# Attention and FFN block: the weighted sum in two halves of the queries, and odd rows of maxima in two halves of the keys

**Profile.** One profiled execution on the slowest core, in us unless ns is written; L12 is line 12 of the kernel. 1 busy time (PEld: TensorE's weight loads), 2 busy tenths in 40 slices (PEclk: granted clock), 3 DMA queues, 4 the chain that ended last, 5 costly groups with the idle time before them and its releaser, 6 DMA issues.

```text
span 1027.3 us, 19887 instructions
## 1 busy us (share of the span) xinstructions
PE 984.4 (96%) x5895; PEld 528.1 (51%) x5895; DVE 817.9 (80%) x1023; ACT 677.7 (66%) x1273; POOL 216.4 (21%) x166
## 2 busy tenths in 40 slices
PE   8999999999999999999999999999999999999995
PEld 6877533333333333333333333333342688888884
DVE  4368899999999999999999999999942466666665
ACT  3332677777777777777777777777776445545542
POOL 4754400000000000000000000000001456666643
PEclk9999999999999999999999999999996899999999
DMA  7894213403133032230331304313202222222001
GB/s 268 235 315 172 84 30 51 69 21 53 40 55 52 22 53 48 43 55 22 52 56 38 52 22 67 52 27 61 76 7 67 70 65 83 82 82 75 28 21 42
DMA packets 47730, 72.16 MB, mean 70 GB/s; under 512 B 9808, under 2 KB 21712, under 8 KB 47696
## 3 DMA queue, kind: packets, MB, share of 16 engines
q1 hardware_dynamic: 43184, 67.15, 28.0%
q10 hardware_dynamic: 4512, 4.59, 1.3%
HBM read 45.49 MB, written 25.69 MB: 69 GB/s over the span
## 4 chain that ended last, share of the span: by engine, by line
PE 74%; ACT 13%; DVE 5%; issue 4%; DMA 2%; POOL 1%; SPq 0%; DVEq 0%; POOLq 0%; ACTq 0%
PE ps L613 25%; PE ps L527 24%; ACT probs L824 12%; PE ps L711 8%; PE ps L751 5%; PE ps L553 4%; PE ps L635 2%; PE ps L482 2%; PE ps L560 2%; DMA q_parts<-parts 1%; DVE mx L991 1%; PE ps L643 1%; DVE fused L1168 1%; PE ps L491 1%; DVE x L1127 1%
## 5 line engine op out<-in xcount | busy, mean ns | idle before, releaser
L991 DVE TENSOR_REDUCE mx<-ps 128x1 f32<-128x1024 f32 x512 | 602.3, 1217 | 43.0 <-PE ps L482 42.9
L824 ACT ACTIVATE probs<-ps 128x512 f32<-128x512 f32 x1024 | 529.2, 603 | 155.8 <-PE ps L527 155.8
L482 PE MATMUL ps<-k_stack,q_stack 48*128 48x512 f32 x1024 | 396.4, 467 | 2.2 <-DVE mx L991 2.1
L527 PE MATMUL ps<-q_stack,k_stack 50*128 50x512 f32 x1024 | 377.8, 450 | 19.9 <-ACT probs L824 3.5
L527 PEld LDWEIGHTS ps<-q_stack,k_stack 50*128 50x128 f32 x1024 | 168.9, 185 | 308.7 <-ACT probs L824 278.1
L613 PE MATMUL ps<-probs,v_ones 128*32 128x512 f32 x2048 | 277.1, 613 | 0.7 <-ACT probs L824 0.7
L482 PEld LDWEIGHTS ps<-k_stack,q_stack 48*128 48x128 f32 x1024 | 164.9, 184 | 31.5 <-DVE mx L991 14.1
L1264 POOL COPY v_ones<-v_all 128x512 f32 (+1 forms) x16 | 9.8, 614 | 572.1 <-PE ps L613 572.1
L1168 DVE SCALAR_TENSOR_TENSOR fused<-ps,su_sb,silu 128x512 f32<-128x512 f32 x64 | 47.3, 747 | 69.6 <-ACT silu L901 52.1
L1353 POOL TENSOR_TENSOR f_lo<-fused,f_hi 128x512 fp32r<-128x512 f32 x64 | 84.4, 1320 | 61.8 <-ACT f_hi L906 60.8
L906 ACT ACTIVATE f_hi<-fused 128x512 fp32r<-128x512 f32 x64 | 40.4, 631 | 67.1 <-DVE fused L1168 67.1
(11 more groups left out here) (96 smaller groups left out, 797.7 us busy)
## 6 DMA issues: line engine op xcount, KB each, us to landing
k_stack<-k_parts SPq DMA_DIRECT2D x96, 128.0 KB, 4.5
q_stack<-q_parts SPq DMA_DIRECT2D x192, 64.0 KB, 4.7
q_parts<-parts SPq DMA_DIRECT2D x16, 512.0 KB, 3.6
k_parts<-parts SPq DMA_DIRECT2D x16, 512.0 KB, 3.1
x_raw<-x_cols SPq DMA_DIRECT2D x8, 512.0 KB, 5.7
y_raw<-o_sb SPq DMA_DIRECT2D x128, 32.0 KB
y_in<-y_raw SPq DMA_DIRECT2D x16, 256.0 KB
r_in<-row_rinv SPq DMA_DIRECT2D x16, 256.0 KB
```

The costliest lines, as they stand in the source:

```text
L482: ins = nc.tensor.matmul(mscore[r % 2][:, half * NB:(half + 1) * NB], q_stack[p][at, qc, h, qt * P:(qt + 1) * P], k_stack[p][at, h, half * ...
L527: nc.tensor.matmul(score_bank(n), k_stack[p][at, h, kt * P:(kt + 1) * P], q_stack[p][at, qc, h, :], start=True, stop=True).then_inc(score_ ...
L824: nc.scalar.activation(probs[:, rt % 2, h, :], score_bank(G * rt + h), ACT.Exp, scale=SCALE)\
L991: nc.vector.tensor_reduce(out=mx[:, (r // MPC) % 2, at:at + 1], in_=mscore[r % 2], axis=AX.X, op=ALU.max).then_inc(mscore_free[r % 2], 1)
```

**Timings so far.**

| what | before |
|---|---|
| median of 3 runs | 1019.43 us |
| the profiled execution: time, span | 1029.12 us, 1027.3 us |
| mean granted TensorE clock | 0.986 |
| PE busy | 984.4 us (96%) |
| VectorE (DVE) busy | 817.9 us (80%) |
| ScalarE (ACT) busy | 677.7 us (66%) |
| chain that ended last | PE 74%, ACT 13%, DVE 5%, issue 4% |

**Computes.**

```python
# x: [4, 1024, 256] fp32; 16 heads of 16; FFN 256 -> 1024 -> 256 with int8 weights
q, k, v = heads(x @ wq.T), heads(x @ wk.T), heads(x @ wv.T)
q, k = apply_rope(q, k, sin, cos)
att = softmax(einsum('bhqd,bhkd->bhqk', q, k) / sqrt(16))
y = einsum('bhqk,bhkd->bhqd', att, v).transpose(0, 2, 1, 3).reshape(b, t, c)
x = layernorm(x + y @ wo.T)
ffn = qmatmul(silu(qmatmul(x, w_gate, s_gate)) * qmatmul(x, w_up, s_up), w_down, s_down)
x = layernorm(x + ffn)
```

**Patch.** The four weighted sums of a step are taken first for queries 0 to 255 and, after the third score of the step, for queries 256 to 511. The rows of maxima move by one half-row against the scores, so that a step holds the second half of an even row, the two halves of an odd row and the first half of the next even row; the order of heads in the scores changes so that a score and the half-row beside it still use different row groups. An odd row is handed over and reduced by halves of 512 into `mx_half`, and one more `tensor_tensor` joins the halves of 8 maxima, once in 8 steps.

```diff
@@ -58,7 +58,7 @@
     MPC = G * TPC
     MPG = QC * MPC
     MAX_HEAD = (2, 0, 3, 1)
-    SCORE_HEAD = (2, 0, 1, 3)
+    SCORE_HEAD = (0, 1, 2, 3)
     RING = 3
     EPC = KT * G
     FIRST_T = MPC + 3
@@ -115,6 +115,7 @@
             x_raw = sb_in(raw, "x_raw", [P, 2, KC, CH], fp32)
         probs = sb("probs", [P, 2, G, CH], fp32)
         mx = sb("mx", [P, 2, MPC], fp32)
+        mx_half = sb("mx_half", [P, 2, MPC // 2, 2], fp32)
         mx_parts = sb("mx_parts", [P, P], fp32r)
         mx_rows = sb("mx_rows", [PARTS * MPC, P], fp32)
         o_sb = sb("o_sb", [P, 2, CH], fp32)
@@ -214,7 +215,7 @@
         k_ones = [sem(f"k_ones{p}") for p in range(2)]
         v_ones_done = [sem(f"v_ones_done{p}") for p in range(2)]
         v_ready = sem("v_ready")
-        mscore_full = sem("mscore_full")
+        mscore_full, mhalf_full, mx_joined = sem("mscore_full"), sem("mhalf_full"), sem("mx_joined")
         mscore_free = [sem(f"mscore_free{k}") for k in range(2)]
         mx_step, mx_split, mx_transposed = sem("mx_step"), sem("mx_split"), sem("mx_transposed")
         mx_copied, shift_loaded = sem("mx_copied"), sem("shift_loaded")
@@ -477,13 +478,17 @@
                 p, rg = (r // MPG) % 2, r % MPG
                 qc, qt = rg // MPC, (rg % MPC) // G
                 at, h = max_rows(r)
-                if half == 0:
-                    pe.wait_ge(mscore_free[r % 2], MPG * i + r // 2)
+                if r % 2 == 0 and half == 0:
+                    pe.wait_ge(mscore_free[0], MPG * i + r // 2)
+                if r % 2 == 1 and r > 1:
+                    pe.wait_ge(mscore_free[1], 2 * MPG * i + 2 * (r // 2) + half - 1)
                 ins = nc.tensor.matmul(mscore[r % 2][:, half * NB:(half + 1) * NB],
                                        q_stack[p][at, qc, h, qt * P:(qt + 1) * P],
                                        k_stack[p][at, h, half * NB:(half + 1) * NB],
                                        start=True, stop=True)
-                if half == 1:
+                if r % 2 == 1:
+                    ins.then_inc(mhalf_full, 1)
+                elif half == 1:
                     ins.then_inc(mscore_full, 1)
 
             def transpose_max(c, dst):
@@ -605,25 +610,29 @@
             chunk(7, 1, range(8), 20, (2, 4))
 
 
-            def times_v(t, rt):
+            def times_v(t, rt, part):
 
                 p, kt = (rt // (QC * KT)) % 2, rt % KT
-                pe.wait_ge(exp_done, G * (t + 1))
+                cols = slice(part * CH // 2, (part + 1) * CH // 2)
+                if part == 0:
+                    pe.wait_ge(exp_done, G * (t + 1))
                 for n, h in enumerate(SCORE_HEAD):
-                    ins = nc.tensor.matmul(pv[2 * HD * h:2 * HD * (h + 1), :], v_ones[p][:, kt, h, :],
-                                           probs[:, rt % 2, n, :], start=(kt == 0), stop=(kt == KT - 1),
+                    ins = nc.tensor.matmul(pv[2 * HD * h:2 * HD * (h + 1), cols], v_ones[p][:, kt, h, :],
+                                           probs[:, rt % 2, n, cols], start=(kt == 0 and part == 0), stop=(kt == KT - 1),
                                            skip_group_check=True)
-                ins.then_inc(pv_done, 1)
+                if part == 1:
+                    ins.then_inc(pv_done, 1)
 
             first_scores(0)
+            max_scores(0, FIRST_MAX, 0)
             first_scores(1)
-            max_scores(0, FIRST_MAX, 0)
+            max_scores(0, FIRST_MAX, 1)
             first_scores(2)
-            max_scores(0, FIRST_MAX, 1)
             first_scores(3)
             first_scores(4)
             max_scores(0, FIRST_MAX + 1, 0)
             max_scores(0, FIRST_MAX + 1, 1)
+            max_scores(0, FIRST_MAX + 2, 0)
 
             pe.wait_ge(proj_read[7], START + CHUNKS)
 
@@ -650,21 +659,22 @@
                     if G * (j + 2) // EPC == QC:
 
                         pe.wait_ge(k_ones[1], 1)
-                    r = 2 * j + LEAD
-                    ahead = not (last and r >= 2 * MPG)
-                    if ahead and r % MPC == 0:
-                        p, qc = (r // MPG) % 2, (r // MPC) % QC
-                        if qc == 0:
-                            pe.wait_ge(k_loaded[p], STACK_LOAD * (i + 1 + (r // MPG) // 2))
-                        pe.wait_ge(q_loaded[p][qc], STACK_LOAD * (i + 1 + (r // MPG) // 2))
 
                     def beside(m):
 
                         n = G * (j + 1) + m + 1
                         if not (last and n >= G * STEPS):
                             scores(i, n, last)
-                        if ahead:
-                            max_scores(i, r + m // 2, m % 2)
+
+                        r, half = divmod(2 * (2 * j + LEAD) + 1 + m, 2)
+                        if last and r >= 2 * MPG:
+                            return
+                        if r % MPC == 0 and half == 0:
+                            p, qc = (r // MPG) % 2, (r // MPC) % QC
+                            if qc == 0:
+                                pe.wait_ge(k_loaded[p], STACK_LOAD * (i + 1 + (r // MPG) // 2))
+                            pe.wait_ge(q_loaded[p][qc], STACK_LOAD * (i + 1 + (r // MPG) // 2))
+                        max_scores(i, r, half)
 
                     beside(0)
                     beside(1)
@@ -673,18 +683,19 @@
                     if j % KT == 0:
 
                         pe.wait_ge(pv_free, START + 4 * i + j // KT)
-                    times_v(t, j)
+                    times_v(t, j, 0)
                     if j % KT == 4 and not (last and j == STEPS - 4):
 
                         k = j // KT
                         pe.wait_ge(exp_done, 2 * QC * EPC * i + EPC * k + 21)
                         transpose_max(4 * i + k + 1, turned_bank(k))
                     beside(2)
+                    times_v(t, j, 1)
                     beside(3)
                     if last and j == ATTN0_STEP:
 
                         for k in range(2):
-                            pe.wait_ge(mscore_free[k], GROUPS * MPG // 2)
+                            pe.wait_ge(mscore_free[k], (k + 1) * GROUPS * MPG // 2)
                         pe.wait_ge(wo_split, 2)
                         attn_out(0, attn0_ps)
                     if last and j == X1T0_STEP:
@@ -986,10 +997,17 @@
 
             def row_max(i, r):
 
-                dve.wait_ge(mscore_full, 2 * MPG * i + r + 1)
                 at = MAX_HEAD[r % G] * TPC + (r % MPC) // G
-                nc.vector.tensor_reduce(out=mx[:, (r // MPC) % 2, at:at + 1], in_=mscore[r % 2],
-                                        axis=AX.X, op=ALU.max).then_inc(mscore_free[r % 2], 1)
+                if r % 2 == 0:
+                    dve.wait_ge(mscore_full, MPG * i + r // 2 + 1)
+                    nc.vector.tensor_reduce(out=mx[:, (r // MPC) % 2, at:at + 1], in_=mscore[0],
+                                            axis=AX.X, op=ALU.max).then_inc(mscore_free[0], 1)
+                else:
+                    for half in range(2):
+                        dve.wait_ge(mhalf_full, 2 * (MPG * i + r // 2) + half + 1)
+                        nc.vector.tensor_reduce(out=mx_half[:, (r // MPC) % 2, at, half:half + 1],
+                                                in_=mscore[1][:, half * NB:(half + 1) * NB],
+                                                axis=AX.X, op=ALU.max).then_inc(mscore_free[1], 1)
 
             def mx_halves(rc):
                 return mx[:, rc % 2, :].rearrange("p (half m) -> p half m", half=HALVES)
@@ -997,7 +1015,10 @@
             def split_max_first(c, rc):
 
                 for k in range(2):
-                    dve.wait_ge(mscore_free[k], MPC // 2 * (c + 1))
+                    dve.wait_ge(mscore_free[k], (k + 1) * MPC // 2 * (c + 1))
+                nc.vector.tensor_tensor(mx[:, rc % 2, 0:MPC // 2], mx_half[:, rc % 2, :, 0], mx_half[:, rc % 2, :, 1],
+                                        ALU.max).then_inc(mx_joined, 1)
+                dve.wait_ge(mx_joined, c + 1)
                 nc.vector.tensor_scalar(mx_part[0], mx_halves(rc), -1.0, None, ALU.mult).then_inc(mx_step, 1)
 
             def split_max(c, rc):
```

**Predicted.** TensorE's loop bounded a step; after the split, VectorE at 2.56 to 2.62 us of work becomes tighter. About 2.58 us a step against 2.62 over 256 steps saves 10 us: 1009 us, range 994 to 1030.

**After the run.** New time over old: 1.107, so slower.

The changed kernel takes 1134.12 us (median of 4 runs, 1126.24 to 1162.15), the kernel before 1023.11 us beside it (4 runs). The ratio is 1.107, with a 95% interval of 1.101 to 1.114: slower by about 110 us, where 10 us of gain had been forecast. Some runs of each kernel have a lower mean granted clock and a longer time (the kernel before, in the runs beside the experiments: 1017 to 1020 us at 0.995 to 0.997, 1025 to 1030 us at 0.984 to 0.989), and the ratios leave out those over 1.5% above the fastest, while the medians and ranges do not.

The account below looks back on a forecast made before the run.

Parts of the forecast that it names:

- What bounds a step is TensorE's order of work: Attention step: score 0.44, exponential 0.60, next score 0.50, weighted sum 1.00 us; 2.54 us, some 2.6 with issue gaps.
- the 2.42 to 2.57 forecast: TensorE's own work per attention step after the split, in us: four score pairs plus both halves of the weighted sum.
- 1.0 to 1.15 for both: Estimated us for the two halves of the weighted sum in an attention step, against 1.00 us whole.
- The odd row in two reductions: VectorE in an attention step: two reductions of 512 cost up to 0.14 us more, less where they overlap.
- forecast 2.56 to 2.62: VectorE's work per attention step in us: 2.46 before, up to 0.14 for two reductions, 0.02 for joining halves.
- VectorE's waits for filled rows: Attention phase: VectorE's waits for half-filled rows shrink because odd rows are handed over by halves; no separate size given.
- I expect about 2.58 us a step: 256 x 0.04 is 10 us saved: Attention phase, 32 steps in each of eight bodies: a step falls from 2.62 to about 2.58 us.
- the phases around it stay as they are: Outside the attention phase: the other phases are unchanged, with no time added or saved there.
- The way to a slower kernel that it named: Halves: reductions of 0.75 us or weighted sums of 0.6 each, step 2.72, total 1045 us; slower by over 1%: 0.24.

**Why the prediction was wrong.**

The prediction was 1009 us, 994 to 1030, about 10 us faster. The kernel became 10.7% slower (1134.12 against 1023.11 us).

The main cause is the length of TensorE's loop. Splitting the weighted sum in two doubles its matmuls and weight loads, and a turn of the loop over the attention bodies (32 steps each) grows from 1245 to 1821 recorded instructions. The turn of before stayed resident (no packet of the instruction queue between 210 and 700 us, the branch back 0.2 us by its own record); the longer one is fetched anew each time (43 packets), the branch back takes 5.9 to 6.3 us, and at each of the six TensorE stands still for about 5.5 us (32.8 us in all). Each pause then brings the granted clock from 1.0 (2.4 GHz) to 0.5 (1.2 GHz), where a step takes 4.32 us instead of 2.47; the clock stayed down for 14 to 68 us. By the starts of the copies of v, which come once in half a body, the half body across a branch took 51.8, 58.0, 57.4, 55.7, 72.6 and 74.5 us, where one without takes 42.6: 370 - 6 x 42.6 = 114 us, 33 of them the pauses, 81 the clock. With that loop written out and nothing else touched, the changed kernel took 1024.35 us, 110 less. With the weighted sum put back in one piece a turn was 1309 recorded instructions, and there was no pause and no packet; with the halved sum alone, 1757, and all six pauses were there. The kernel before, given a loop turn of two bodies, got two pauses and lost 1.6%; and pauses of 4.1 us put into the written-out change brought 83 us back, 58 of them by the clock.

By the Trainium skill, "TensorE: Matmul & The Clock Gate", Part 1, the half rate is the state of rest and activity releases it. The fall after a pause agrees. The release came late here: TensorE was shown busy all of the 27 us from 300 to 327, mostly at 0.5, and the longest dip of this trace lasted 68 us, while the page, for modelling, puts the ramp at less than 1% of a typical span; here the measurement decides, 81 us of 1134.

The prediction, point by point:

- "What bounds a step is TensorE's order of work", the loop of score, exponential, score and weighted sum: right. With the sum whole that loop is the chain, in the kernel before and with the halved maxima alone; in the changed kernel it is gone from the chain, and a plain step at full clock takes 2.47 us, inside the 2.42 to 2.57 forecast. Half a weighted sum is 0.57 us, the upper end of what was assumed (1.0 to 1.15 for both).
- The odd row in two reductions, up to 0.14 us more a step: right. Each half takes 680 ns, together 1.36 against 1.22, and VectorE's work rose from 2.46 to 2.55 us a step (81.58 us in the 32 steps of 85 us), forecast 2.56 to 2.62. VectorE's waits for filled rows shrank as said, in 300 us from 18.8 us before to 2.4 at most in the written-out change.
- "I expect about 2.58 us a step: 256 x 0.04 is 10 us saved": too hopeful by 0.08. The mean is 85.1 / 32 = 2.66 us in the written-out change, against 2.64 before (84.4 / 32; the 2.62 was counted from the maxima of a window), so written out the change gains nothing: ratio 1.000 (0.996 to 1.004). The sum had no term for VectorE standing idle ahead of the copy of the finished sum, once in eight steps: the second half of the sum now ends later in the step, VectorE waits for it (8.9 us ahead of 14 copies, 0.08 us a step, none before), and, 96% busy, comes late to the next half rows; TensorE waits for these, and that step takes 3.47 us. This is read from the traces; no run tested it alone. The 1024.35 us of the written-out change lie inside the range of 994 to 1030, but not by the gain that was forecast.
- The step that failed, and decided the outcome, is that this saving was taken for all 256 steps with the clock and the loop of before: "the phases around it stay as they are", with no term for the instructions of eight more recorded matmuls and eight more weight loads in each of the 32 steps of a hardware loop's turn (512 of the 576 that a turn gained). What stood in its place: 33 us of pauses at six branches back and 81 us of half clock behind them. The way to a slower kernel that it named was a higher fixed cost of the halves (1045 us), not this one.

What the parts are worth by themselves also came out: the halved rows with the moved half-rows, but the weighted sum whole, took 1049.28 us (ratio 1.027), 30 us more, as the half-row between the score and the sum now has a wait of its own and starts 0.09 to 0.29 us behind the score. The halved sum without them took 1216.34 us (its fastest run 1199.28), with all the pauses and 45.8 us a half body at full clock, where the kernel before takes 42.1. Together, with the loop written out, they take 42.6 and come out even.

Left open: where between 1309 and 1757 recorded instructions the limit lies, and why some dips last 14 us and others 68 after like pauses.

**What to carry to other kernels.**

Before splitting an instruction inside a hardware loop, count the instructions of one turn on that engine, and look at the instruction queue in the stretch: here the loop whose branch back took 0.2 us had no packets there, and the split ended that. Where a turn does grow too long, write the loop out: straight code was fetched without a pause. And a pause of 4 to 6 us of TensorE is to be priced with the clock behind it, not by its length alone: here six cost 33 us themselves and 81 us of clock, and the two of the loop turn of two bodies 10 us and 9 us. Last, a result that comes later in the step can leave the engine that copies it out idle: look at the idle time ahead of that copy.

**What the runs showed of the hardware that was not expected.**

- 36 instruction packets of 16 KB read during straight code cost nothing that shows, while about nine for each turn of a loop cost about 5.5 us of standing still, all of it at the branch: its record is 0.2 us long in the loops that moved no packets and 5.2 to 7.1 us in the three that did.
- Loop turns of 1245 and 1309 instruction records moved no packets between 210 and 700 us; turns of 1757, 1821 and 2487 were refetched.
- After a pause of 4 to 6 us the clock stayed at 0.5 for very different times, though TensorE was shown busy throughout: in the kernel with pauses put in, the clock of 0.83 from 580 to 600 us is (1 - 0.83) x 2 x 20 = 7 us at half rate behind one pause, and behind another it was at 0.50 from 680 to 760 us without a break. With the halved sum alone one dip lasted 133 us.
